# Multiplying by the plain inputs while the adjacency matrix is loaded, with two queues for its rows

### Which function is being tuned?

```python
h = relu(layernorm(x))
U = softmax(where(adj > 0, leaky(h @ a[:F] + (h @ a[F:]).T), -9e15))   # layer 0
feat = shrink(OMC2 * h + U @ h - h * rowsum)
x = x + mix(feat, U @ feat, rowsum, h0)
h = relu(layernorm(x))                                                 # layer 1
x = x + relu(adj_tanh @ (tanh(h @ W_proj + b_proj) @ W_gcn) + b_gcn)
h = relu(layernorm(x))                                                 # layer 2
x = x + merge(net1((2 + eps1) * (adj @ h)), net2((2 + eps2) * (adj @ x2)))
h = relu(layernorm(x))                                                 # layer 3
att = softmax(where(adj > 0, leaky(h @ a1 + (y @ a2).T), -9e15))       # y is input2
out = x + (att * 0.5 * adj.sum(1) + 0.5 * adj) @ y
```

### Which lines change?

A new pass "x" comes first. While the matrix is loaded, it multiplies each strip by 512 columns: y and x2, split into high and low halves (RX). ScalarE and VectorE put the halves together (`ax_high`, `combine_x`), and the sums are stored in memory and loaded again in layers 2 and 3. The norm, the scores and the columns of pass a are computed by VectorE during pass x, between them the coding of the strips 0 to 11; the strips 12 to 15 are coded during pass a. Pass a has no loading any more. The passes 1 and 2 multiply by the layer's own 256 columns alone, with two strips interleaved at their start, pass b by 256 columns per mask in place of 264. In passes b, 1 and 2 VectorE reads the sums from PSUM itself (ScalarE evacuated them before). The columns of a, b, 1 and 2 are held in three parts of RR, and most of those of b, and all of 1 and 2, are written there directly and not by way of memory. GH holds one mask per strip parity, taken for a whole strip in one instruction in passes a and b. Of the pieces of the matrix SyncE issues the even ones, as before when a buffer has been transposed; ScalarE issues the odd ones, each behind the copy of the pair of pieces that used the buffer before. GpSimd's queue carries some other transfers.

```diff
--- before.py
+++ after.py
...
+LATE = 12
+LATE_PACE = [2, 2] + [1] * 12 + [0, 0]
...
+        RX = halves[:, 0:T * 512].rearrange("p (t c) -> p t c", c=512)
+        tiles = lambda k, n, c: RR[:, k, 0:n * c].rearrange("p (t c) -> p t c", c=c)
+        RA = tiles(0, 16, RW), tiles(2, 16, RW)
+        RB = tiles(0, 16, 512), tiles(1, 16, 512)
+        R1 = tiles(2, T, 256)
+        R2 = tiles(0, T, 256)
+        R3 = tiles(1, 16, RW), tiles(2, 16, RW)
...
+            def rows(s, q):
+                cp, it, cc = q // 4, q % 4 // 2, q % 2
+                c = 2 * cp + cc
+                if s * 16 + q >= 4:
+                    sp.wait_ge(sm("rows_used"), s * 16 + q - 3)
+                ld(STG[:, q % 4, :], adj[s * SW + it * D:s * SW + (it + 1) * D, c * 512:(c + 1) * 512], f"rows_in{q % 4}")
...
+            for q in (0, 2):
+                rows(0, q)
+            ld(PX, tile_rows(x), "x_in")
+            for s in range(S):
+                for q in range(4 if s == 0 else 0, 16, 2):
+                    rows(s, q)
+                    if q == 8 and s >= 3:
+                        store_ax(s - 3)
...
+            for c in range(4):
+                t = slice(8 * c, 8 * c + 8)
+                v.do(ts(WKC[:, 2 * (c % 2)], PY[:, t, :], SM[:, 16:17], None, ALU.mult))
+                dve.wait_ge(sm("rx_high"), 2 * c + 1)
+                v.did(stt(RX[:, t, 256:384], RX[:, t, 0:128], -LO, WKC[:, 2 * (c % 2)], ALU.mult, ALU.add))
+                dve.wait_ge(sm("rx_high"), 2 * c + 2)
+                dve.wait_ge(sm("rx_wide"), c + 1)
+                stt(RX[:, t, 384:512], RX[:, t, 128:256], -LO, WKC[:, 2 * (c % 2) + 1], ALU.mult, ALU.add)\
+                    .then_inc(sm("rx_ready"), 1)
...
+            def combine_x(s):
+                for it in range(2):
+                    dve.wait_ge(sm("ax_high"), 2 * s + it + 1)
+                    hi = EVx[:, s % 2, it * 256:(it + 1) * 256]
+                    stt(hi, ps[2 + 2 * (s % 2) + it][:, 256:512], 1.0 / LO, hi, ALU.mult, ALU.add).then_inc(sm("ax_ready"), 1)
...
+            def code(s, chunks):
+                late = s >= LATE
+                tmp = TMPS if late else TMP0
+                for ch in chunks:
+                    if ch == 0:
+                        n = 2 if 4 <= s < 12 else s % 2
+                        dve.wait_ge(sm(f"f1_in{n}"), 128 if n == 2 else 16 * (s // 2 + 1 if s < 4 else s // 2 - 3))
+                        if s == LATE:
+                            dve.wait_ge(sm("rows_used"), 16 * S)
+                        dve.wait_ge(sm("at_ready"), 8 * s + 8)
+                    done = 8 * s + 2 * ch
+                    if done >= 8:
+                        dve.wait_ge(sm("v_code"), done - 6)
+                    for jb in range(8 * ch, 8 * ch + 8):
+                        o = (jb - 8 * ch) * SW
+                        ins = compare(tmp[:, ch, o:o + SW], f1_home(s), 0, jb)
+                    ins.then_inc(sm("v_code"), 1)
+                    dve.wait_ge(sm("v_code"), done + 1)
+                    if ch == 0:
+                        dve.wait_ge(sm("prod_x"), 2 * s + 2)
+                    at = at_chunk(s, ch)
+                    tt(at, at, tmp[:, ch, :].bitcast(I32), ALU.bitwise_and).then_inc(sm("v_code"), 1)
+                    if ch == CH - 1:
+                        dve.engine_nop().then_inc(sm("compared"), 1)
...
+            for s in range(2, LATE):
+                for n in COMBINED.get(s, ()):
+                    combine_x(n)
+                code(s, range(CH))
...
+            def take(s, n, used):
+                if used:
+                    dve.wait_ge(sm(used[0]), used[1])
+                if n == 0:
+                    dve.wait_ge(sm("v_code"), 8 * max(s + 1, LATE))
+                ts(GHI[:, s % 2, :], AT[:, s * SB:(s + 1) * SB].bitcast(I32), POSITIVE[0], every(POSITIVE[1]),
+                   ALU.logical_shift_right, ALU.bitwise_and).then_inc(sm("taken"), 1)
...
+            late = [(s, ch) for s in range(LATE, S) for ch in range(CH)]
+            for s in range(S):
+                if s > 0:
+                    filter_1(s - 1)
+                    if s + 1 < S:
+                        take(s + 1, 0, ("prod_a", 2 * s))
+                    else:
+                        take(0, 1, ("prod_a", 2 * s))
+                    filter_2(s - 1)
+                for n in range(LATE_PACE[s]):
+                    k = sum(LATE_PACE[:s]) + n
+                    code(late[k][0], (late[k][1],))
...
+            def odd_rows(s, q):
+                it = q % 4 // 2
+                c = 2 * (q // 4) + 1
+                ld(STG[:, q % 4, :], adj[s * SW + it * D:s * SW + (it + 1) * D, c * 512:(c + 1) * 512], f"rows_in{q % 4}")
...
+            def keep(s, r):
+                if r == 0:
...
                 act.wait_ge(sm("rows_used"), s * 16 + (2 * r + 2))
                 cp, it = r // 2, r % 2
+                dst = AT[:, s * SB:(s + 1) * SB].rearrange("p (j i) -> p j i", i=SW)[:, 8 * cp:8 * cp + 8, it * D:(it + 1) * D]
                 A(dst, ps[r % 2][:].bitcast(BF16).rearrange("p (j i) -> p j i", i=D), ACT.Copy, scale=float(EDGE))\
                     .then_inc(sm("at_ready"), 1)
+                q = 2 * r + 5
+                if q < 16:
+                    odd_rows(s, q)
+                elif s + 1 < S:
+                    odd_rows(s + 1, q - 16)
...
+            def x_strip(s):
+                for u, (it, c8) in enumerate(crossed if s in (0, S - 1) else straight):
+                    if s + 1 < S and u % 2 == 0:
+                        transpose_pair(s + 1, u // 2)
+                    if s == F1_STRIP and u == 0:
+                        f1_transposed()
+                    if c8 == 0 and s >= 2:
+                        pe.wait_ge(sm("ax_ready"), 2 * (s - 2) + it + 1)
+                    if c8 % 2 == 0:
+                        pe.wait_ge(sm("at_ready"), s * 8 + c8 + it + 1)
+                        if s == 0:
+                            pe.wait_ge(sm("rx_ready"), c8 // 2 + 1)
+                    for jb in range(4 * c8, 4 * c8 + 4):
+                        ins = pe.matmul(ps[2 + 2 * (s % 2) + it][:], left(s, jb, it), RX[:, jb, :],
+                                        start=jb == 0, stop=jb == T - 1)
+                    if c8 == 7:
+                        ins.then_inc(sm("prod_x"), 1)
+                    elif s == S - 1 and it == 1 and c8 in (2, 4):
+                        ins.then_inc(sm("R_free"), 1)
...
+            def masked(phase, s, order, banks, right, width, ready, entry, hooks):
+                for u, (it, c8) in enumerate(order):
                     if u in hooks:
                         hooks[u]()
-                    if c8 == 0 and not first(s):
-                        pe.wait_ge(sm("ev_" + phase), s * 2 + (it - 1))
-                    if it == 0 and c8 % 2 == 0:
-                        pe.wait_ge(sm("masks_ready"), (s + q0) * 4 + (c8 // 2 + 1))
-                        if first(s):
-                            r_ready(c8 // 2)
+                    if c8 == 0:
+                        entry(it)
+                    ready(it, c8)
                     for jb in range(4 * c8, 4 * c8 + 4):
                         for g in range(2):
-                            b = 2 + 2 * it + g
                             o = jb * SW + it * D
-                            left = ATf[:, s * SB + o:s * SB + o + D] if g else GHf[:, par, 0, o:o + D]
-                            ins = pe.matmul(ps[b][:, 0:RH], left, R3[:, jb, g * RH:(g + 1) * RH],
+                            ins = pe.matmul(ps[banks[it][g]][:, 0:width], left(s, jb, it) if g else GHf[:, s % 2, o:o + D],
+                                            right[jb // 16][:, jb % 16, g * width:(g + 1) * width],
                                             start=jb == 0, stop=jb == T - 1, skip_group_check=True)
                     if c8 == 7:
                         ins.then_inc(sm("prod_" + phase), 1)
-                    elif last(s) and it == 1 and c8 % 2 == 1:
-                        ins.then_inc(sm("R_free"), 1)
+                    elif phase == "a" and s == S - 1 and it == 1 and c8 in (1, 3):
+                        ins.then_inc(sm("Rb_free"), 1)
...
+            for s in range(S):
+                x_strip(s)
...
+                masked("a", s, crossed if s == S - 1 else straight, BANKS_A, RA, RH, ready_a, entry_a, {})
...
+                masked("b", s, crossed if s == 0 else straight, BANKS_B, RB, 256, ready_b, entry_b, chain(s - 1) if s > 0 else {})
...
+            def plain(phase, s, it, c8, bank, right):
+                for jb in range(4 * c8, 4 * c8 + 4):
+                    ins = pe.matmul(ps[bank][:, 0:256], left(s, jb, it), right[:, jb, :], start=jb == 0, stop=jb == T - 1)
+                if c8 == 7:
+                    ins.then_inc(sm("prod_" + phase), 1)
...
+            opening = [(s, it, c8) for c8 in range(7) for s in range(2) for it in range(2)] + [(s, it, 7) for s in range(2) for it in range(2)]
...
```

(284 more changed lines are left out.)

1143 lines of the change are left out of this document (501 added, 642 removed).

### Where does the old version spend its time?

One profiled execution on the slowest core, in us unless ns is written; L12 is line 12 of the kernel. 1 busy time (PEld: TensorE's weight loads), 2 busy tenths in 40 slices (PEclk: granted clock), 3 DMA queues, 4 the chain that ended last, 5 costly groups with the idle time before them and its releaser, 6 DMA issues.

```text
span 1544.1 us, 25023 instructions
## 1 busy us (share of the span) xinstructions
PE 1315.2 (85%) x9769; PEld 948.2 (61%) x9769; DVE 910.6 (59%) x2922; ACT 557.9 (36%) x897; POOL 48.5 (3%) x76
## 2 busy tenths in 40 slices
PE   0016099998998899999799999999999997999996
PEld 0005078787787788888444444355555555888885
DVE  5988488998987243333122222135665557978774
ACT  0054655565553577777521122122222221010100
POOL 3000000000000000000000000000000000000000
PEclk9998599999999999999899999999999996999998
DMA  7127787777774211111411011400000002111110
GB/s 219 44 77 180 162 268 241 246 247 235 242 243 157 67 42 46 38 49 39 141 56 38 31 42 41 136 15 14 15 18 14 14 21 120 48 33 42 37 33 26
DMA packets 125064, 145.89 MB, mean 94 GB/s; under 512 B 19296, under 2 KB 84880, under 8 KB 122768
## 3 DMA queue, kind: packets, MB, share of 16 engines
q1 hardware_dynamic: 100272, 135.74, 27.6%
q10 hardware_dynamic: 24672, 8.52, 2.8%
HBM read 112.47 MB, written 31.75 MB: 93 GB/s over the span
## 4 chain that ended last, share of the span: by engine, by line
issue 82%; PE 14%; DVE 2%; POOL 1%; POOLq 0%; DMA 0%; ACT 0%; DVEq 0%; SPq 0%
PE ps L1534 14%; DVE GH L701 1%; POOL AT L511 1%; DVE AT L549 0%; DVE AT L706 0%; POOL MV L519 0%; POOLq L521 0%; DMA F1R<-f 0%; DVE AT L552 0%; DVE GH L709 0%; POOL ST L499 0%; ACT WB L1447 0%; DVE T L769 0%; ACT EV L1307 0%; DVE ST L1054 0%
## 5 line engine op out<-in xcount | busy, mean ns | idle before, releaser
L1534 PE MATMUL ps<-R,GH 128*128 128x264 f16 x3072 | 706.7, 278 | 11.1 <-DMA R<-rb_s 6.4
L1534 PE MATMUL ps<-R,AT 128*128 128x264 f16 x3072 | 706.5, 278 | 0.0
L1593 PE MATMUL ps<-R,AT 128*128 128x512 f16 x2048 | 461.4, 381 | 8.4 <-DMA R<-r_s 5.0
L1593 PEld LDWEIGHTS ps<-R,AT 128*128 128x128 fp8e4 x2048 | 201.0, 98 | 240.1 <-DMA R<-r_s 6.0
L1534 PEld LDWEIGHTS ps<-R,GH 128*128 128x128 fp8e4 x3072 | 302.4, 98 | 58.0 <-issue 6.7
L1534 PEld LDWEIGHTS ps<-R,AT 128*128 128x128 fp8e4 x3072 | 302.4, 98 | 46.5
L701 DVE TENSOR_SCALAR GH<-F1R,F2N 128x256 uint8<-128x256 f32 x1024 | 283.7, 347 | 15.9 <-ACT AT L1295 12.8
L1307 ACT ACTIVATE EV<-ps 128x264 f32<-128x264 f32 (+1 forms) x256 | 100.5, 437 | 420.8 <-PE ps L1534 264.8
L1510 PE MATMUL ps<-IDB,STG 128*128 128x128 bf16 x1024 | 88.7, 226 | 169.9 <-ACT AT L1295 110.8
L1510 PEld LDWEIGHTS ps<-IDB,STG 128*128 128x128 bf16 x1024 | 68.8, 101 | 186.8 <-ACT AT L1295 113.1
L1295 ACT ACTIVATE AT<-ps 128x1024 uint8<-128x1024 bf16 x128 | 130.5, 1022 | 109.9 <-PE ps L1510 109.1
(11 more groups left out here) (193 smaller groups left out, 740.2 us busy)
## 6 DMA issues: line engine op xcount, KB each, us to landing
STG<-in_adj_dram SPq DMA_DIRECT2D x256, 256.0 KB, 3.6
r_s<-AT ACTq DMA_DIRECT2D x4, 2048.0 KB, 14.5
R<-r_s SPq DMA_DIRECT2D x8, 1024.0 KB, 5.0
rb_s<-ST SPq DMA_DIRECT2D x16, 264.0 KB, 3.4
R<-rb_s SPq DMA_DIRECT2D x4, 1056.0 KB, 5.0
R<-r_s SPq DMA_DIRECT2D x4, 1056.0 KB, 8.2
F1R<-f SPq DMA_DIRECT2D x32, 128.0 KB, 3.7
r_s<-ST SPq DMA_DIRECT2D x32, 128.0 KB, 1.8
```

The source lines that it names most:

```text
L1534: ins = pe.matmul(ps[b][:, 0:RH], left, R3[:, jb, g * RH:(g + 1) * RH], start=jb == 0, stop=jb == T - 1, skip_group_check=True)
L1593: ins = pe.matmul(ps[2 * (1 - par) + it][:], ATf[:, s * SB + o:s * SB + o + D], R5[:, jb, :], start=jb == 0, stop=jb == T - 1)
```

### What were the times without the change?

| | |
|---|---|
| time, median of 3 | 1546.06 us (1544.73 to 1548.28) |
| profiled execution: its time, its span | 1545.96 us, 1544.1 us |
| mean granted clock of TensorE, of 1 | 0.966 |
| TensorE matmul busy | 1315.2 us, 85% of the span |
| VectorE busy | 910.6 us, 59% |
| ScalarE busy | 557.9 us, 36% |
| read from memory, written | 112.47 MB, 31.75 MB |

### What was expected?

TensorE was taken to bound the kernel from 195 us on; loading end near 372, masked passes 474, plain passes about 120 and 207, last pass and tail about 250, seams 17 gave 1440 us, 1395 to 1500 eight times in ten.

### What happened to the run time?

The edit saved 6.5% of the run time.

The changed kernel takes 1448.1 us (median of 4, 1443.56 to 1450.67) against 1547.17 us before (median of 4, 1544.73 to 1552.2): the ratio is 0.9353, 95% interval 0.9317 to 0.9388. The forecast was 1440 us.

The account below looks back on a forecast made before the run.

Parts of the forecast that it names:

- the start of TensorE's products: Whole kernel: the earlier start, not the amount of work, is won; TensorE worked only 31.99 of the 85 us before 195.
- start of the loading stage's products: Before the loading stage: the columns y and x2 need only a range and a split, done by about 48 us.
- end of the loading stage: Loading stage: 16 strips of 20.3 us each, after the split columns, end near 372 us.
- the two masked passes of layer 0: After loading: masked products get a pass of their own; two masked passes of 237 us make 474.
- the two halved plain passes: Plain stages: half their columns move into loading; the first falls to about 120 us, the second, with its networks, about 207.
- last masked pass and tail: End of the kernel: the last pass and the tail take about 250 us.
- seams beside these: Between the stages: seams add 17 us to the sum.
- the strip of the loading stage: Loading stage: a strip takes 20.3 us instead of 21.5, with cheaper plain columns and fewer VectorE instructions.
- The strongest way to the other side: Loading stage: ScalarE copies delay odd pieces, landing grows to 5 us; 120 us more, end near 1560; slower 0.07.

### Why was the prediction right, and where one term was off?

The prediction said that the start of TensorE's products, and not the amount of its work, is what is won. That is so. TensorE is busy 1315.2 us before and 1314.1 after; up to the end of the stage that loads the matrix it is idle 188.8 us before and 90.7 after, and behind it 40.0 and 43.2. The main cause of the 99 us is therefore that the loading stage multiplies by columns which are ready early, so that its products begin at 48.5 us, and that the norm, the scores and the splits of the attention columns run on VectorE beside it, and no longer ahead of it. A run shows it in the other direction: with one wait added, so that the products of the loading stage began 40.1 us later, that stage ended 40.1 us later and the kernel took 1490.89 us, 42.8 more. Neither VectorE nor the loads took any of the delay up.

Term by term, in us of the changed kernel (cut at the first product of each pass: 48.5, 396.3, 867.3 and 1193.7 us):

| term of the sum | predicted | measured |
|---|---|---|
| start of the loading stage's products | 48 | 48.5 |
| end of the loading stage | 372 | 396.3 |
| the two masked passes of layer 0 | 474 | 471 |
| the two halved plain passes | 120 + 207 | 326 |
| last masked pass and tail | 250 | 254 |
| seams beside these | 17 | none, they lie in the terms |

The step that was mis-sized is the strip of the loading stage: I took 20.3 us for each of 16, and the mean is 348/16 = 21.7. It isn't the strip itself: from 240 to 390 us, where the matrix is loaded nearly alone, one takes 19.6 us. The 34 us between 16 x 19.6 = 314 and 348 are about the length of TensorE's six longest waits for pieces of the matrix, 34.2 of the 49.5 us of such waits in the stage. Of these 34.2, 31.5 stand behind four bulk transfers that the change puts beside the loads: 4.0 us behind a store of 2 MB, 10.7 behind one of 4.2 MB, 16.9 behind a load of 2.1 MB and a store of 4.2 MB; the other 2.7 stand behind eight loads of scores of 128 KB each. Beside the last two bulk transfers a piece took 12.6 us to land and not 4.1. With these two taken out of the loading stage (one left out, one moved behind it) the waits behind them went and the kernel took 1435.45 us, 12.7 less; with the same bytes cut into parts and spread over the loading of several strips it took 1457.02 us, 8.9 more. So the two transfers cost by lying beside the loads, and cutting them up doesn't take the cost away: what delays a piece delays TensorE. For the first two stores this is read from the order in time alone; no run takes them out. That the four buffers leave a load no time to spare is my reading of it; more buffers were not tried. I had the diff's transfers on GpSimd's queue before me and gave them no term. That the total came out within 8 us is partly luck, since the loading stage was 24 us too short and the seams 17 too long.

The strongest way to the other side was that a piece issued by ScalarE waits for the copy ahead of it. It does not, and the pieces landed in 4.1 us (median of the whole kernel), not in the 5 that this needed. In the timeline of the changed kernel the issue stands 0.01 us behind the start of the copy, not behind its end:

```profile
54.08 1.02 ACT L1340 ACTIVATE AT<-ps 128x1024 uint8<-128x1024 bf16 x1 [1.05 <-PE ps L1538]
54.09 0.34 ACTq L1300 DMA_DIRECT2D STG<-in_adj_dram  x1
```

And the second queue is worth nothing here either way: with all pieces issued by SyncE the kernel took 1444.03 us, ratio 0.9315 (0.9290 to 0.9341) to the kernel before, beside 0.9353 (0.9317 to 0.9388) with two queues. The Trainium skill, "DMA: Bandwidth & Descriptors", section "Issuing engines are not separate DMA queues", says that transfers started by different engines run on the same 16 DMA engines, and that starting them on several saves only the time to start them; both the run with one queue and the late pieces beside GpSimd's transfers agree.

### What carries over to other kernels?

Where the first stage of a kernel waits for a long prologue, look for products in later stages that need little of it, and do these while the input is loaded: the gain is the idle time at the start, and it comes through whole if the loading stage is bound by the engine that starts earlier. Price every transfer that is put beside a load with few buffers: count the megabytes, and move them out of that stage; cutting them up didn't help here. A second issuing queue was no second path here.

### What did the runs show of the hardware that I had not expected?

- A DMA issue that follows an instruction on ScalarE went out 0.01 us after that instruction had begun, 1.0 us ahead of its end.
- From 150 to 168 us, with 4.2 MB stored beside the matrix, the DMA engines were 91% busy and moved 354 GB/s, and TensorE worked 7.31 of 18 us:

```profile
150.00:168.00 18.00, 7.31 (x46) 3.79 (x45) 14.01 (x53) 3.35 (x4) 1.61 (x3) 0.77 0.91 354
```

  The Trainium skill, "DMA: Bandwidth & Descriptors", section "Where 436 GB/s comes from", gives about 358 GB/s as the limit of one core's memory traffic. This trace does not show it as one: in the 16 us from 150 to 166 alone the engines moved 380 GB/s at 96% busy, with one core running the kernel.
- A wait costs more than its length: after 4.00 us without work the next eight products of 512 columns took 3.62 us, where eight take 1.89 in the strips around them, and the granted clock of the stretch from 205 to 238 us was 0.75 with the long waits and 1.00 with two bulk transfers taken out. That is TensorE at 1.2 GHz in place of 2.4 for a part of the stretch.
- With one queue the pieces landed in 3.6 us and with two in 4.1 (medians from the issue), and the loading stage took 346 and 348 us.
